# The last group's closing steps become a fifth stream of the late part, and split pieces are loaded into two buffers

## Chip, cores and metric

One NeuronCore of a Trainium2 chip runs the whole program. The metric is the device time of one execution in microseconds; less is better. PE is the matmul engine (TensorE), DVE the vector engine, ACT the scalar engine, POOL is GpSimd, and SP is the engine whose queue issues nearly all DMAs of this kernel.

## What is computed

A small vision tower on 64 images of 25 tokens (5 x 5 patches of 80 x 80 pixels), 192 wide: patch embedding, a linear attention block, an attention block with a mixture of experts, a causal attention block, and a second attention block with a mixture of experts. Cut to what the change touches, the end of the linear attention block, and what follows:

```python
out = out.transpose(1, 3, 0, 2, 4).reshape(b, n, G * INNER)        # 3072 wide
fused = gelu(_ln(out @ Wf + bf, gf, betaf))                         # 768 wide
h = h + fused @ Wo + bo                                             # 192 wide
# then: h + ffn(layernorm(h)): attention, top-2 of 8 experts, in float32
for e in range(E):
    he = gelu(t @ w1[e].T + b1[e]); ye = he @ w2[e].T + b2[e]
    out = out + cw[:, e:e + 1] * ye
```

## The kernel before

**Two parts.** The 1600 tokens are 16 tiles (4 images, padded to 128 rows each), taken as 4 groups of 4 tiles. The linear part makes one pass for each group (`lin_passes`; `lin_pe`, `lin_act`, `lin_dve`, `lin_pool`, `lin_sp` are the parts of each engine). The late part then runs everything else. Engines work through their own instructions in order and wait on semaphores.

**A pass** makes queries, their layer norm and the attention (24 chunks), and ends in the fuse phase: `out @ Wf` in 24 pieces (`fuse_piece`, line 1581), 18 matmuls of 400 columns each, the weights split into float16 high and low parts. `load_wf` (SP) brings a piece of weights, `split_wf_act` and `split_wf_dve` split it. The phase ends with the copy of the last sixth to `y768` (ACT, line 949), behind which ACT begins the next pass with the first gelu of the queries (line 874).

**The tail** of a group is the layer norm over 768, gelu and `Wo`: mean (PE, line 1555), center (DVE, 1136), square (ACT, 856), variance (PE, 1560), standard deviation (ACT, 859), reciprocal and scale (DVE, 1140 and 1143), six gelus (ACT, 864) and, for each of 4 tiles, a product with `Wo` (PE, 1546) and two adds into `hid` (DVE, 1128 and 1130; the second counts `hid_done`). The tail of group i is woven into pass i+1. That of group 3 runs by itself (`last_tail`), and all engines wait for `hid_done` of 16 tiles before the late part.

**Split pieces.** Beside the passes, the weights of the experts are split into float16 halves and written to DRAM (`split_w`): 16 pieces (`STAGES`) a pass. A piece is loaded by SP into `stage` (`stage_load`, line 600), copied by ACT into the high half of `stage16` (816), subtracted by DVE into the low half (1070), and stored by SP (`stage_store`, 609; 612 for the bias row). There is one `stage` and one `stage16`, so that the next load is issued behind a piece's store. Four pieces stand at the chunks 2, 9, 20 and 21 (`STAGE_AT`), the other 12 behind every second piece of the fuse phase, the last behind the last.

**The late part** has four streams: F (fronts: layer norm, q, v, k of an attention job; norm, ranking and routing of the experts), S (scores, softmax, projection of a job), B (the blocks of the experts) and G (gathers). Strings in `MERGE` give each engine's order by hand. The first steps are F for groups 0 and 1 (turn, q, v, k), S for both, then `m_stats`, `m_norm`, `m_turn`, `m_rank` of both, `route` 0, and only then the first blocks of B. `m_norm` of ACT (line 1019) writes the float16 rows of a group into the tile `rows`; SP stores them to `token_x` (`sp_rows_out`, 677). There is one `rows`, so ACT's `m_norm` of group 1 waits for the store of group 0 (`rows_out`).

**SP** issues 11 loads for the late part behind the last fuse piece, then experts 0 to 3, waits for `hid_done`, and issues the rest and experts 4 to 7. Only behind these does it come to `sp_rows_out`. An expert is three loads (`sp_expert`, 655).

## Time and profile before

| | |
|---|---|
| median of 3 runs | 1960.8 us (1959.88 to 1964.26) |
| the profiled execution's own time | 1962.0 us |
| its span, first to last instruction | 1960.1 us |
| PE / DVE / ACT / POOL busy | 85% / 54% / 50% / 24% |
| mean granted clock of PE | 0.906 of 2.4 GHz |
| chain that ended last | PE 53%, DVE 11%, issue 11%, DMA 10%, ACT 8% |

The busy share is a mean over two parts with different limits. The chain that ended last is read backwards from the end: what released each step. In it "DMA stage<-w" and "DMA stage<-b", the loads of the split pieces, hold 5% and 3%. In the profile, a time is counted from the first instruction. A granted clock of 1.0 is 2.4 GHz, of 0.5 is 1.2 GHz.

### The profile page before, as it was taken

The numbers are of one execution on the slowest core, as the hardware profiler recorded it, in microseconds if no ns is written. First come the engines' busy times: TensorE is split into PE (matmuls) and PEld (weight loads), VectorE is DVE, ScalarE is ACT, GpSimd is POOL, SyncE is SP. The second block draws the span as 40 slices with busy tenths as digits, with TensorE's granted clock in tenths as the row PEclk, the third lists the DMA queues.
The fourth block names the chain that finished last, engine by engine and source line by source line (L and its number), as shares of the span: only waits on it lengthen the run. The fifth ranks groups of instructions, "written<-read, shape, count | busy, mean of one in ns | idle before, by whom it ended". The sixth has DMA issues, their size and how long they took to land.

```text
span 1960.1 us, 39866 instructions
## 1 busy us (share of the span) xinstructions
PE 1661.3 (85%) x14852; PEld 1169.8 (60%) x14852; DVE 1050.2 (54%) x2041; ACT 977.2 (50%) x2084; POOL 473.4 (24%) x506
## 2 busy tenths in 40 slices
PE   6979998899979899898997575699889957998693
PEld 6637653467534675445753444588767855877672
DVE  4448643676535774456832266475257765776201
ACT  3468545685356763467732121365345634655341
POOL 0101100011000210001100111445543444454854
PEclk9979998999989999898998675699889977999797
DMA  6410262101631006400065600011120261001312
GB/s 218 135 33 2 66 209 79 37 2 43 207 105 37 2 10 206 137 25 13 2 180 153 171 1 16 17 34 38 50 53 18 72 185 37 22 18 42 84 38 59
DMA packets 78955, 139.99 MB, mean 71 GB/s; under 512 B 10824, under 2 KB 46096, under 8 KB 78512
## 3 DMA queue, kind: packets, MB, share of 16 engines
q1 hardware_dynamic: 70896, 120.56, 20.7%
q0 software_dynamic: 6912, 14.16, 3.2%
q8 instruction: 128, 2.10, 0.5%
q10 hardware_dynamic: 960, 2.69, 0.5%
q14 instruction: 59, 0.48, 0.1%
HBM read 105.82 MB, written 31.56 MB: 70 GB/s over the span
## 4 chain that ended last, share of the span: by engine, by line
PE 53%; DVE 11%; issue 11%; DMA 10%; ACT 8%; POOL 4%; SPq 3%; POOLq 0%; ACTq 0%; DVEq 0%
PE bank L1876 7%; PE psum_s L1888 5%; DMA stage<-w 5%; PE bank L1595 4%; PE psum_s L1605 4%; DMA stage<-b 3%; PE psum_o L1789 3%; PE psum_s L1637 2%; PE psum_o L1697 2%; DVE stage L1070 2%; PE psum_o L1656 2%; PE psum_s L1729 2%; POOL yg L795 2%; PE psum_o L1778 2%; PE bank L1671 2%
## 5 line engine op out<-in xcount | busy, mean ns | idle before, releaser
L1876 PE MATMUL bank<-xb,experts 96*128 96x128 f16 (+1 forms) x2880 | 219.5, 227 | 1.6 <-ACT arrival L1052 1.1
L782 POOL TENSOR_TENSOR arrival<-arrival 128x384 f16<-128x384 f32 x160 | 150.6, 949 | 263.6 <-ACT arrival L1052 263.0
L1876 PEld LDWEIGHTS bank<-xb,experts 96*128 (+3 forms) x2880 | 189.2, 100 | 27.9 <-issue 9.9
L1888 PE MATMUL psum_s<-experts,arrival 128*128 (+1 forms) x1440 | 142.0, 255 | 10.2 <-POOL arrival L782 8.0
L1581 PE MATMUL bank<-feat,wf_high 128*128 128x400 f16 x576 | 144.6, 333 | 0.0
L1581 PE MATMUL psum_s<-feat,wf_high 128*128 128x400 f16 x576 | 144.5, 332 | 0.0
L1188 DVE RECIPROCAL rec<-denb 128x200 f32<-128x200 f32 x96 | 133.7, 1393 | 12.1 <-ACT denb L899 12.1
L726 POOL TENSOR_TENSOR scor<-scor,rec 128x200 f32<-128x200 f32 x96 | 58.5, 610 | 334.5 <-DVE rec L1188 334.5
L816 ACT ACTIVATE stage<-stage 97x768 f16<-97x768 f32 (+1 forms) x64 | 48.6, 759 | 175.4 <-DMA stage<-w 110.5
L1888 PEld LDWEIGHTS psum_s<-experts,arrival 128*128 128x128 f16 x1440 | 119.7, 101 | 26.2 <-issue 14.8
L1050 ACT ACTIVATE arrival<-bank 128x384 f16<-128x384 f32 x160 | 79.0, 494 | 106.1 <-PE bank L1876 82.9
L1158 DVE COPY feat<-psum_s 128x400 f32<-128x400 f32 x96 | 54.9, 573 | 143.3 <-PE psum_s L1605 143.2
L1070 DVE SCALAR_TENSOR_TENSOR stage<-stage 97x768 f16<-97x768 f32 (+1 forms) x64 | 54.8, 856 | 142.8 <-ACT stage L816 142.8
L1605 PE MATMUL psum_s<-gq,center_sb 128*128 128x400 f32 x192 | 89.6, 550 | 43.7 <-ACT gq L874 43.7
L1320 DVE STREAM_TRANSPOSE pT<-pr 32x384 f32<-32x384 f32 x192 | 109.2, 569 | 21.4 <-PE psum_o L1778 19.1
L714 POOL TENSOR_TENSOR pool_junk<-half 128x1 f32<-128x1 f32 x4 | 1.1, 267 | 482.9 <-PE psum_o L1546 439.0
L1117 DVE SCALAR_TENSOR_TENSOR wf_low<-wf_new,wf_high 128x768 f16<-128x768 f32 x96 | 92.3, 987 | 33.0 <-ACT wf_high L849 32.5
L849 ACT ACTIVATE wf_high<-wf_new 128x768 f16<-128x768 f32 x96 | 77.7, 835 | 58.7 <-PE bank L1581 23.6
L1489 DVE SCALAR_TENSOR_TENSOR hid<-yg,share,hid 128x192 f32<-128x192 f32 x32 | 14.9, 466 | 170.1 <-DMA yg<-sorted_y,place 170.1
L1595 PE MATMUL bank<-xT,wqt_high 96*128 96x400 f16 x384 | 103.4, 351 | 1.7 <-issue 1.1
L1581 PE MATMUL psum_s<-feat,wf_low 128*128 128x400 f16 x288 | 95.8, 332 | 0.0
L1581 PE MATMUL bank<-feat,wf_low 128*128 128x400 f16 x288 | 95.8, 332 | 0.0
(266 smaller groups left out, 3866.6 us busy)
## 6 DMA issues: line engine op xcount, KB each, us to landing
wf_new<-wf SPq DMA_DIRECT2D x96, 384.0 KB, 4.2
stage<-w SPq DMA_DIRECT2D x64, 288.0 KB
split_w<-stage SPq DMA_DIRECT2D x64, 288.0 KB
experts<-split_w SPq DMA_DIRECT2D x32, 576.0 KB
sorted_y<-arrival SPq DMA_DIRECT2D x80, 96.0 KB
patch_t<-patches SPq DMA_DIRECT2D x16, 384.0 KB, 4.0
token_x<-rows_or_spots SPq DMA_DIRECT2D x8, 384.0 KB, 2.6
feat<-wqT ACTq DMA_DIRECT2D x2, 1152.0 KB, 14.8
```

The lines of the kernel that those rows point to most:

```text
L782: pool.tensor_tensor(he[B % 2][1][:, 3 * j:3 * j + 3, :], geluf[j].rearrange("p (m n) -> p m n", n=128), he[B % 2][0][:, 3 * j:3 * j + 3, ...
L849: act.activation(wf16[0][:, q % SLOTS, :, :], wf_new[:, q % SLOTS, :, :], ACT.Copy, scale=W_SCALE)\
L1050: act.activation(he[B % 2][0][:, 3 * j:3 * j + 3, :].rearrange("p m n -> p (m n)"), PB[j][:, 0:3 * 128], ACT.Gelu, scale=1 / W_SCALE)
L1070: dve.scalar_tensor_tensor(stage16[0:rows_, 1, 0:size], stage[0:rows_, 0:size], W_SCALE, stage16[0:rows_, 0, 0:size], ALU.mult, ALU.subtra ...
L1117: dve.scalar_tensor_tensor(wf16[1][:, q % SLOTS, :, :], wf_new[:, q % SLOTS, :, :], W_SCALE, wf16[0][:, q % SLOTS, :, :], ALU.mult, ALU.su ...
L1188: dve.reciprocal(rec[:, 2 * QQ * (n % 2):2 * QQ * (n % 2) + 2 * QQ], denb[:, n % 2, 0:2 * QQ])\
L1320: last = dve.transpose(pT[32 * b:32 * b + 32, :, 32 * b:32 * b + 32], pr[32 * b:32 * b + 32, t, :, :])
L1581: last = pe.matmul(PB[WF_BANKS[m % 2]][:, 0:TOK], wf16[a][:, q % SLOTS, c % QC, :], out16[b][:, c, :], start=(c == 0 and r == 0), stop=(c ...
L1595: last = pe.matmul(PB[s % 2][:, 0:TOK], wqt[a][:, k, s, :], compact(x16[b][:, k, :]), start=(k == 0 and r == 0), stop=(k == KC - 1 and r = ...
L1605: pe.matmul(PB[2 + c % 2][:, 0:TOK], center[:, :], gq[:, c % 2, :], start=True, stop=True)\
L1876: last = pe.matmul(PB[j][:, 128 * m:128 * m + 128], experts[0:FC + k, weight_cols(B, at, 128)], xb[B % 2][0:FC + k, KC * x + k, :], start= ...
L1888: last = pe.matmul(PB[2][:, 0:D], he[B % 2][x][:, m, :], experts[:, weight_cols(B, at, D)], start=(m == 0 and r == 0), stop=(m == FM - 1 a ...
```

## The change

**Closing steps as a stream T.** `last_tail` and the waits for 16 tiles at the head of the late part are gone. The steps of group 3's tail (mean, center, square, var, std, rec, scale, 6 gelus, 4 of `last`) are a fifth stream in `MERGE`; their sums use other banks of PSUM (3, 0 and 1). Each group's first layer norm waits for its own 4 tiles of `hid_done`. The order of the other streams is rewritten too. POOL's fills for the late part are behind the fourth fuse piece of the last pass.

**Buffers.** Tiles of the linear part which the tail reads now lie first, under the space of experts 0 to 4. Now 12, these loads are issued one behind each fuse piece from 6 on (`late_load`). Behind the passes SP issues experts 5 to 7, waits for `hid_done` of 16 tiles, issues experts 0 to 4 and then comes to the rows.

**Two buffers for pieces.** `stage` is doubled, loads are issued two pieces ahead; `stage16` stays single. The early pieces stand at the chunks 1, 4, 8, 20 and 23, so that 11 are left for the fuse phase and none behind its last two pieces.

```diff
-FIRST_EXPERTS = 4
+FIRST_EXPERTS = 5
+LATE_AT = 6
...
-        STAGE_AT = [2, 9, 20, 21]
+        STAGE_AT = [1, 4, 8, 20, 23]
...
-            return EARLY_STAGES + p // 2 if p % 2 else None
+            return EARLY_STAGES + p // 2 if p % 2 and EARLY_STAGES + p // 2 < STAGES else None
...
-        stage = sb("stage", [128, KC * FF // 2], lin)
+        stage = sb("stage", [128, 2, KC * FF // 2], lin)
...
+        def closing():
+
+            return [("mean",), ("center",), ("square",), ("var",), ("std",), ("rec",), ("scale",)] \
+                + [("gelu", m) for m in range(WM)] + [("last", t) for t in range(GT)]
...
-            pe=("FFFFSSFFFSFSSSSSSSSSFFSSSFSFSSSSFFFFFFBFBBFBFBBFBBBBSBBSFBBFBFBSFSSBBBSBSBSBSBSBSBBBSBBBBFFBBBSBSBSBBFSFSBSSBS"
+            pe=("TFFTFFSSTFTTFSFSSFSSSSSSSTFFSSSSFSFSSSFFFFFFBFBBFBFBBFBBBBSBBSBFBBFBBBFSBFSSBBBSBSBSSBBSBSBBBSBBBBBFBFSBBSBBSB"
...
                 for s in range(EARLY_STAGES):
                     stage_store(i, s)
-                    stage_load(i, s + 1)
+                    stage_load(i, s + 2)
...
+                    if not front and p >= LATE_AT and p - LATE_AT < LATE_LOADS:
+                        late_load(p - LATE_AT)
...
-            lin_passes(pe, lin_pe)
-            last_tail(tail_pe)
+            lin_passes(pe, lin_pe)
...
             sp.wait_ge(stage_out, stage_count(GROUPS, 0))
+            sp.wait_ge(wf_used, GROUPS * PIECES)
+            for e in range(FIRST_EXPERTS, E):
+                sp_expert(0, e)
...
+            sp.wait_ge(hid_done, TILES)
             for e in range(FIRST_EXPERTS):
                 sp_expert(0, e)
-            sp.wait_ge(hid_done, TILES)
...
             def stats_dve(v):
                 n, g = JOBS[v]
+                if n == 0:
+                    dve.wait_ge(hid_done, GT * (g + 1))
```

PE behind the last fuse matmul, before (`upos` and `uneg` hold `y768` and its squares, `patch_t` the gelu's result, `xn` the normed rows of group 0):

```order
L1581 MATMUL psum_s<-feat,wf_low 128x400
L1555 MATMUL psum_o<-upos,mean_sb 128x400 [waits wf_free]
L1555 MATMUL psum_o<-upos,mean_sb 128x400 x5
L1560 MATMUL psum_o<-uneg,mean_sb 128x400 [waits ysq_done]
L1560 MATMUL psum_o<-uneg,mean_sb 128x400 x5
L1546 MATMUL psum_o<-wo_sb,patch_t 128x192 [waits fused_done]
L1546 MATMUL psum_o<-wo_sb,patch_t 128x192 x11
```

The whole tail stands here by itself, ahead of anything of the late part. And now, on the same engine, from the first projection (q) of group 0, which stands behind the mean and the transposes of `xn`:

```order
L1765 MATMUL psum_s<-xTa,qkv_w 96x400 [waits f_xT]
L1765 MATMUL psum_s<-xTa,qkv_w 96x400
L1765 MATMUL psum_o<-xTa,qkv_w 96x400 x2
L1597 MATMUL psum_s<-uneg,mean_sb 128x400 [waits ysq_done]
L1597 MATMUL psum_s<-uneg,mean_sb 128x400 x5
L1782 MATMUL psum_s<-qkv_w,xTa 128x192 [waits f_q]
L1782 MATMUL psum_s<-qkv_w,xTa 128x192 x3
L1782 MATMUL psum_o<-qkv_w,xTa 128x192 x4
L1765 MATMUL psum_s<-xTa,qkv_w 96x400 [waits f_v]
```

The variance (L1597, L1560 before) has moved between q and v of group 0; the products with `Wo` come behind the scores.

DVE at `m_stats` of group 1, before:

```order
L1337 BN_STATS mstats<-xres 128x6 [waits s_y]
L1337 BN_STATS mstats<-xres 128x6 x3
L1341 BN_AGGR mmv<-mstats 128x2 [waits m_chain]
L1341 BN_AGGR mmv<-mstats 128x2 x3
L1344 TENSOR_SCALAR mve<-mmv 128x4 [waits m_chain]
L1350 TENSOR_SCALAR mxn<-xres,mmv,mrstd 128x192 [waits m_rs]
L1350 TENSOR_SCALAR mxn<-xres,mmv,mrstd 128x192 x3
```

The norm of group 1 (L1350) follows its statistics directly. And now, in the same place:

```order
L1362 BN_STATS mstats<-xres 128x6 [waits s_y]
L1362 BN_STATS mstats<-xres 128x6 x3
L1366 BN_AGGR mmv<-mstats 128x2 [waits m_chain]
L1366 BN_AGGR mmv<-mstats 128x2 x3
L1369 TENSOR_SCALAR mve<-mmv 128x4 [waits m_chain]
L1152 TENSOR_TENSOR hid<-hid,bank 128x192 [waits z_ready]
L1154 TENSOR_TENSOR hid<-hid,bob 128x192 [waits z_added]
L1375 TENSOR_SCALAR mxn<-xres,mmv,mrstd 128x192 [waits m_rs]
```

The adds of the sixteenth tile (L1152, L1154), which complete `hid_done`, stand here.

SP ahead of the rows, now: the last loads that stand ahead of the wait for `hid_done`, and the first behind it.

```order
L680 DMA qkv_w<-a_qkv 96x1152
L681 DMA proj_w<-a_proj 128x576
L682 DMA v_b<-a_vb 128x192
L670 DMA experts<-split_w 96x2x1536 [waits hid_done]
L670 DMA experts<-split_b 1x2x1536
L670 DMA experts<-split_w 128x2x1152
```

This group of three loads stands five times (experts 0 to 4), and the store of the rows of group 0 (L692) behind the fifteenth; before, the loads behind `hid_done` were those of experts 4 to 7 and six others.

## Rows read from the trace of the kernel before

**Rows 1.** Stretches: us, busy (count) of PE, PEld, DVE, ACT, POOL; PEclk, DMA share, GB/s.

```profile
221.40:296.30 74.90, 74.90 (x452) 43.74 (x451) 34.74 (x54) 28.98 (x43) 1.63 (x2) 1.00 0.62 185
302.00:312.00 10.00, 5.52 (x12) 2.74 (x13) 1.78 (x3) 5.08 (x8) 0.00 (x0) 0.51 0.44 152
```

**Rows 2.** Timeline: start, us, engine, line, operation; [idle before <-releaser]; end of the last group.

```profile
1051.57 0.33 PE L1581 MATMUL psum_s<-feat,wf_low 128*128 128x400 f16 x1
...
1060.45 0.58 ACT L949 ACTIVATE upos<-psum_s,fcol 128x400 f32<-128x400 f32 x1
...
1061.08 7.10 PE L1555 MATMUL psum_o<-upos,mean_sb 128*128 128x400 f32 x12 [9.17 <-ACT upos L949]
...
1079.81 2.65 DVE L1140 RECIPROCAL rec<-scor 128x400 f32<-128x400 f32 x1 [8.95 <-ACT scor L859]
...
1107.52 0.42 PE L1722 MATMUL psum_s<-ident_sb,xn 128*96 128x128 f32 x1 [7.96 <-issue]
```

**Rows 3.** Chain that ended last (start, us, what): first border between two passes.

```profile
304.54 1.28 ACT L874
...
306.48 1.70 PE psum_s L1605 x2
308.18 2.00 PE bank L1595 x6
...
316.05 1.07 PE bank L1595 x6
317.12 0.67 PE psum_s L1605 x2
...
333.83 4.23 PE psum_o L1560 x12
```

**Rows 4.** Waits of PE (us in total, times, longest), at 215:310 and at 362:400.

```profile
PE psum_s L1605 <- ACT gq L874: 8.1, 1, 8.1
...
PE psum_s L1605 <- ACT gq L874: 1.6, 1, 1.6
```

**Rows 5.** Chain that ended last: one split piece in the last fuse phase.

```profile
1014.13 0.85 ACT stage L816
...
1015.01 0.97 DVE stage L1070
...
1016.67 0.66 SPq L612
...
1017.80 3.93 DMA stage<-b
```

**Rows 6.** DMAs by line: out<-in, queue, count, KB each, median us from issue to landing.

```profile
experts<-split_w SPq DMA_DIRECT2D x32, 576.0 KB
...
token_x<-rows_or_spots SPq DMA_DIRECT2D x8, 384.0 KB, 2.6
...
slot_mask_sb<-slot_mask SPq DMA_DIRECT2D x1, 2.0 KB, 18.5
```

**Rows 7.** Stretches, columns as in rows 1: while SP's queue loads experts 0 to 3.

```profile
1067.30:1075.30 8.00, 3.02 (x7) 1.49 (x6) 2.65 (x1) 2.20 (x1) 0.00 (x0) 0.89 0.87 231
1075.30:1087.00 11.70, 3.84 (x9) 1.65 (x7) 5.31 (x2) 3.69 (x5) 0.00 (x0) 0.79 0.96 256
```

**Rows 8.** Stretches of L1729 (twice), L1746: PE, PEld busy, PEclk, DMA, GB/s.

```profile
1107.50:1132.70 25.20, 10.47 (x16) 4.03 (x16) 0.57 0.75 177
1154.00:1160.00 6.00, 2.95 (x8) 1.21 (x8) 0.88 0.01 3
1107.50:1132.70 25.20, 5.49 (x16) 4.98 (x16) 0.57 0.75 177
```

**Rows 9.** Timeline: first scores; `m_stats` of group 1; the rows of group 1.

```profile
1132.70 2.23 PE L1767 MATMUL psum_o<-kexp,qT 96*32 96x150 f32 x32 [3.52 <-DVE kexp L1282]
...
1205.53 1.14 DVE L1337 BATCH_NORM_STATS2 mstats<-xres 128x6 f32<-128x192 f32 x4
...
1214.10 0.84 ACT L1019 ACTIVATE rows_or_spots<-mxn 128x768 f16<-128x768 f32 x1 [10.29 <-POOL mxn L767]
```

More of the change, by code:

```diff
@@ L189, in build @@
         late = ExitStack()
+        experts = sb("experts", [128, E * EXPERT], late, F16)
+        arrival = [sb(f"arrival{a}", [128, KC * FF], late) for a in range(2)]
+        kexp = sb("kexp", [FC, H, TOK], late)
+        xTa = sb("xTa", [FC, KC, PAD], late)
         xres = sb("xres", [128, RES_GROUPS * GT, D], late)
         mxn = sb("mxn", [128, GT, D], late)
-        experts = sb("experts", [128, E * EXPERT], late, F16)
-        arrival = [sb(f"arrival{a}", [128, KC * FF], late) for a in range(2)]
         qk_b = sb("qk_b", [FC, 2, KC], late)
@@ L315, in build @@
         a2_in = sem("a2_in")
-        stage_in, stage_high, stage_low, stage_out = map(sem, ("stage_in", "stage_high", "stage_low", "stage_out"))
+        stage_in = [sem(f"stage_in{a}") for a in range(2)]
+        stage_high, stage_low, stage_out = map(sem, ("stage_high", "stage_low", "stage_out"))
         expert_in = [sem(f"expert_in{e}") for e in range(E)]
@@ L812, in stage_act @@
                 e, half_, name, rows_, size = stage_piece(s)
-                act.wait_ge(stage_in, stage_count(i, s + 1))
+                act.wait_ge(stage_in[s % 2], stage_loaded(i, s))
                 if not isinstance(i, int) or i or s:
                     act.wait_ge(stage_out, stage_count(i, s))
-                act.activation(stage16[0:rows_, 0, 0:size], stage[0:rows_, 0:size], ACT.Copy, scale=W_SCALE).then_inc(stage_high, 1)
+                act.activation(stage16[0:rows_, 0, 0:size], stage[0:rows_, s % 2, 0:size], ACT.Copy, scale=W_SCALE).then_inc(stage_high, 1)
             act.dma_start(ident[:, :], dram["ident"][:, :]).then_inc(ident_in, 16)
@@ L890, in lin_act @@
                 act.wait_ge(rstd_full, i + 1)
-                act.activation(rstd16[0:2 * CHUNKS, :], qrstd[:, :], ACT.Copy, scale=RSTD_SCALE).then_inc(rstd_high, 1)
+                act.activation(rstd16[0:2 * CHUNKS, :], qrstd, ACT.Copy, scale=RSTD_SCALE).then_inc(rstd_high, 1)
                 for c in range(LIN_STEPS):
@@ L1492, in gather_dve, with last_center_dve, last_rec_dve, last_scale_dve @@
                     .then_inc(c_done, 1)
-            dve.wait_ge(hid_done, TILES)
+            def last_center_dve():
+                tail_dve(GROUPS - 1, TAIL["center"], GT, LAST_SUMS, LAST_OUT)
+            def last_rec_dve():
+                tail_dve(GROUPS - 1, TAIL["rec"])
+            def last_scale_dve():
+                tail_dve(GROUPS - 1, TAIL["scale"])
+            def last_out_dve(t):
+                out_dve(GROUPS - 1, t, LAST_OUT)
             dve.wait_ge(late_in, 16 * LATE_LOADS)
@@ L1500, in _ @@
                               head_mask[:, :].unsqueeze(1).to_broadcast([FC, KC, HPC]), ALU.mult).then_inc(key_bias_set, 1)
-            each_step("dve", dict(stats=stats_dve, spread=spread_dve, norm=norm_dve, v=v_dve, keys=keys_dve, score=score_dve,
+            each_step("dve", dict(center=last_center_dve, rec=last_rec_dve, scale=last_scale_dve, last=last_out_dve,
+                           stats=stats_dve, spread=spread_dve, norm=norm_dve, v=v_dve, keys=keys_dve, score=score_dve,
                            soft=soft_dve, pT=pT_dve, proj=proj_dve, m_stats=m_stats_dve, m_norm=m_norm_dve, m_turn=m_turn_dve,
@@ L1545, in out_pe, with tail_pe @@
                 for m in range(WM):
-                    last = pe.matmul(PB[6 + t % 2][:, 0:D], fused[:, m, 128 * t:128 * t + 128], wo[:, m, :],
+                    last = pe.matmul(PB[first + t % 2][:, 0:D], fused[:, m, 128 * t:128 * t + 128], wo[:, m, :],
                                      start=(m == 0), stop=(m == WM - 1))
                 last.then_inc(z_ready, 1)
-            def tail_pe(i, s, outs=GT):
+            def tail_pe(i, s, outs=GT, sums=5, first=6):
                 if s == TAIL["mean"]:
@@ L1554, in tail_pe @@
                     for m in range(WM):
-                        last = pe.matmul(PB[5][:, 0:TOK], mean768[:, :], y768[:, m, :], start=(m == 0), stop=(m == WM - 1))
+                        last = pe.matmul(PB[sums][:, 0:TOK], mean768[:, :], y768[:, m, :], start=(m == 0), stop=(m == WM - 1))
                     last.then_inc(mean_ready, 1)
@@ L1559, in tail_pe @@
                     for m in range(WM):
-                        last = pe.matmul(PB[5][:, 0:TOK], mean768[:, :], ysq[:, m, :], start=(m == 0), stop=(m == WM - 1))
+                        last = pe.matmul(PB[sums][:, 0:TOK], mean768[:, :], ysq[:, m, :], start=(m == 0), stop=(m == WM - 1))
                     last.then_inc(yvar_ready, 1)
```

183 lines of the change are left out of this document (97 added, 86 removed).

## The prediction

> **What bounds the kernel now.** I read the chain that ended last first, since it says what the end hangs on; then the stretches, which give each stage its own limit; then, at the places the chain points to, the timeline and the waits. Three things are to be seen there.
>
> In the fuse phase PE is the bound: 452 matmuls fill 74.90 of 74.90 us at a clock of 1.00 [rows 1], so 0.166 us each and 2.98 us for a piece of 18. The split pieces, which the chain names most often, cost nothing there. They cost at its end. The last piece stands on ACT ahead of the copy to `y768` and of the next pass's first gelu, and PE waits 8.1 us for that gelu [rows 4]. The waits at the other two borders have the same row, with 8.3 and 8.1 us. The clock then stands at 0.51 [rows 1]: the same six query matmuls take 2.00 us there and 1.07 us somewhat later, two of L1605 1.70 and 0.67 us [rows 3].
>
> Behind the fourth pass nothing covers the tail. The last fuse matmul ends at 1051.90 (E from here on), PE waits 9.17 us for ACT, and group 0's first transposes start at 1107.52 [rows 2], 55.6 us behind E.
>
> From there to the first blocks of the experts the late part is a chain of short steps: first scores at E+80.8, `m_stats` of group 1 at E+153.6, its rows on ACT at E+162.2 [rows 9]. What starts that chain earlier should end the kernel earlier.
>
> **The borders between passes (3).** With two `stage` buffers the load leaves the round of a piece. What remains is the single `stage16`: ACT 0.85, DVE 0.97, two store issues of at most 0.66 [rows 5], and the landing of the store, which the trace does not show; the nearest row is the store of 384 KB to `token_x`, 2.6 us [rows 6]. That is 5.7 us for the slower kind of piece, against 5.97 us for two fuse pieces: PE stays the bound, and the last piece, behind fuse piece 21, is done before E. ACT then has behind E one weight split (it stands there before as well; 0.84, taken as that of a piece), the copy 0.58 [rows 2], the table load 1.28 [rows 3] and a gelu of about 0.6, in sum 3.3 us. PE has two products of queries to do, 2 x 1.07. So 1.2 us of the wait remain and 6.9 go. If the long wait goes, so should the slow stretch behind it: (1.70 - 0.67) + (2.00 - 1.07) = 2.0, and as much again as 0.6 for the next two of L1605, 2.6 us. 3 x 9.5 = **28.5 us**.
>
> **Chunk 21 (4 passes).** Piece 4 waited there for its load, and PE 1.6 us for ACT [rows 4]. The load now comes many chunks early. The piece moved to chunk 23 puts one ACT copy (0.7) ahead of the last square. 4 x 0.9 = **3.6 us**.
>
> **From E to the first scores.** The norm of group 0 needs tiles that have long been there, so `xn` waits for PE. ACT's copy 0.6, the mean 4.23 (its twin, the variance, in a full-speed pass [rows 3]): transposes at E+4.9. From transposes to scores it was 25.2 us [rows 2, 9], of which the projections of q, v and k were 10.47 + 5.49 = 16.0 at a clock of 0.57 [rows 8]. Out of a full fuse phase with gaps of a few us I take them at full speed, 2.95 each as the one that ran at a clock of 0.88 [rows 8], 8.9 in all: 18.1 us. Added: the variance, 4.23, of which about 1.1 lies beside ACT's copy of q; and 0.4 by which the reciprocal, 2.65 [rows 2], outlasts v's matmuls on DVE. The center lies beside the transposes, the scale beside k's matmuls, the gelus beside the scores. First scores at E + 4.9 + 18.1 + 3.1 + 0.4 = E+26.5; before, E+80.8. **54.3 us.**
>
> **From the scores to `m_stats` of group 1**, 72.8 us before [rows 9]. Added to it: three products with `Wo` on PE, 2 us each by the four that follow each other in the trace's tail, their adds on DVE, 0.75 each, and ACT's copy for group 1 that now waits behind an exponential, 2.5: 10.7 us if nothing covers them. Against it: the projections of group 1 at full speed throughout, 5.4, and other PE steps, up to 6. I take 0, since both ends rest on the same clock; ends -6 and +11 for the range. So `m_stats` of group 1 at E+99.3.
>
> **The rows, a new wait.** This is the one loss I expect, and it stands on SP. The sixteenth `hid_done` is counted by DVE right behind the statistics of group 1, about 2.5 us after they begin. SP waits for it with experts 0 to 4 and all its later work queued behind, the store of group 0's rows first. That is 15 issues at 0.66, 9.9 us; and 5 x 2 x 576 KB = 5.9 MB [rows 6], which the queue moved at 231 and then 256 GB/s with the DMA engines 0.87 and 0.96 busy [rows 7]: 23.9 us. A 2 KB load behind larger ones took 18.5 us [rows 6], so I let the rows go behind all of that, and land 2.6 us later, 26.5 us after `hid_done`, 29.0 after `m_stats` began. ACT's `m_norm` of group 1 waits for that landing; it began 8.6 us after `m_stats` [rows 9]. Behind ACT wait DVE's low half, PE's ranking, and through the routing the first block. 20.4 us later, less 1.2 for transposes that are done meanwhile: **-19.2 us**. Before, the experts came 80 us ahead of the rows and nobody waited.
>
> The Trainium skill bears on this in DMA: Bandwidth & Descriptors, section "Queues, rings and completion order": descriptors of one ring start in order, but completion is not first in, first out for an issuing engine. Its first half gives the 26.5 us, its second, taken by itself, the second rival below; no run here has yet shown which.
>
> **What is free.** The 12 late loads go between fuse loads, with the DMA engines 0.62 busy [rows 1]; POOL's fills move into the last fuse phase, where POOL has 1.63 us of work; if either collided, PE would show a wait in a fuse phase that has none. The rewritten order behind the first block I cannot price from this trace and take as 0, ends -8 and +8.
>
> **Sum**, against the profiled execution's own 1962.0: 28.5 + 3.6 + 54.3 + 0 - 19.2 = 67.2, so 1894.8. The median lies 1.2 below that execution: **1893 us**.
>
> **Rivals.**
> 1. The forecast: 1893.
> 2. The rows slip between the experts' loads and wait for the issues alone: 9.9 + 0.66 + 2.6 = 13.2 after `hid_done`, 15.7 after `m_stats`, 7.1 late instead of 20.4. For it: the rows are spread over all 16 engines like the experts. Against it: the 18.5 us of 2 KB. 13 us better, 1880.
> 3. The closing steps do not hide: 11 us on the path of scores and softmax, where DVE is the busier engine. 1904.
> 4. The change does not do what it says: the single `stage16` holds a round above 6 us (a store that lands in 3 us or more does that for the slower kind), the last piece is late again, and the borders keep their waits: +28.5, and 8.5 of the 9.17 at the last one. 1930.
> 5. Slower than before: SP waits in order for each store, with the fuse weights' loads behind it. If the round grows so long that the four pieces of lead (12 us) run out, PE starves at 11 rounds a pass. On top of rival 4 the kernel is slower than before when 4 x (11 x (round - 5.97) - 12) exceeds 31, that is from a round of 7.8 us; 9 us would give 1930 + 85 = 2015. For it: loads and stores of the pieces now overlap with 384 KB weight loads. Against it: the DMA engines are 0.62 busy, and the round with the load in it has not starved PE.
>
> **How the numbers follow.** Forecast 0.56, rival 2 0.15, rival 3 0.14, rival 4 0.09, rival 5 0.03, and 0.03 for an outcome still better than rival 2. The forecast with its ends runs from 1879 to 1912, which takes in rivals 2 and 3; downwards a better clock and the unpriced order can add to rival 2, so I go to 1872. Rivals 4 and 5 and the tails, some 0.2, are left out. A difference of 0.2% is about what a measurement of this kernel can tell from none; only rival 5, and part of rival 4 if the late order lost much too, come near that: faster 0.95, same 0.02, slower 0.03.
>
> **What would show it.** Right: the wait of L1605's kind at the borders near 1 us, and no stretch at half the clock there; first transposes 5 us behind the last fuse matmul and first scores some 26; ACT's `m_norm` of group 1 ending a wait of about 20 us for the store of rows, right behind 20 us of a full DMA queue. Wrong: a fuse phase in which PE waits, borders that keep 8 us, or `m_norm` of group 1 released by POOL as before.

## The result: 1867.7 us, and where the 95 us came from

The changed kernel takes 1867.7 us in the median of four executions (1865.4 to 1871.1), beside 1962.5 us for the kernel before on the same chip (four executions, 1959.9 to 1968.7). The ratio is 0.951, with a 95% interval of 0.949 to 0.954. The forecast was 1893 us with a range of 1872 to 1912: the direction was right, and the time lies 4 us below the range. The profiled execution of the changed kernel took 1868.75 us, with a span of 1866.9, against 1962.0 and 1960.1.

From the page of the kernel before, and then from that of the changed one: the busy time of each engine, and the shares of the chain that ended last.

```profile
PE 1661.3 (85%) x14852; PEld 1169.8 (60%) x14852; DVE 1050.2 (54%) x2041; ACT 977.2 (50%) x2084; POOL 473.4 (24%) x506
...
PE 53%; DVE 11%; issue 11%; DMA 10%; ACT 8%; POOL 4%; SPq 3%; POOLq 0%; ACTq 0%; DVEq 0%
```

```profile
PE 1620.9 (87%) x14852; PEld 1148.2 (62%) x14852; DVE 1053.8 (56%) x2041; ACT 981.1 (53%) x2084; POOL 470.4 (25%) x506
...
PE 74%; DVE 10%; ACT 5%; issue 5%; DMA 3%; POOL 3%; SPq 1%; POOLq 0%; DVEq 0%; ACTq 0%
```

The same 14852 matmuls were busy 40.4 us less, at a mean granted clock of 0.930 instead of 0.906 (1661.3 x 0.906 and 1620.9 x 0.930 are 1505 and 1507, the same work). So 40 of the 93 us of span are matmuls that took less time, since fewer of them ran at the lower of the clock's two levels (1.2 GHz), and the other 53 are time in which PE had stood still. The chain now hangs on PE (74% instead of 53%) and hardly on DMA.

The span is best split at five points that both timelines show: the end of the last fuse matmul (E), the first scores, the statistics of the rows of group 1 (`m_stats`), the first matmul of a block (`up`), and the end. The table gives the length of each stretch, and what the prediction had said of the change in it.

| stretch | before, us | after, us | change | forecast |
|---|---|---|---|---|
| start to E | 1051.9 | 1016.1 | -35.8 | -32.1 |
| E to first scores | 80.8 | 25.2 | -55.6 | -54.3 |
| first scores to `m_stats` of group 1 | 72.8 | 67.5 | -5.3 | 0 (-6 to +11) |
| `m_stats` of group 1 to first block | 42.0 | 62.5 | +20.5 | +19.2 |
| first block to the end | 712.5 | 695.6 | -16.9 | 0 (-8 to +8) |

The first two lines and the fourth, which hold the borders, chunk 21, the tail and the rows, came out within 4 us each. The third gained 5.3 us where 0 had been taken, inside its ends. Only the last line lies outside its ends, with 16.9 us where 8 had been allowed; it had not been priced.

**The borders.** The stretches of one fuse phase and of the 10 us behind it (columns as in rows 1), and PE's wait at that border:

```profile
216.00:290.60 74.60, 74.60 (x452) 43.57 (x450) 36.93 (x56) 31.44 (x45) 1.62 (x2) 1.00 0.67 199
290.60:300.60 10.00, 8.75 (x36) 4.71 (x35) 3.46 (x5) 6.72 (x11) 0.00 (x0) 1.00 0.43 123
```

```profile
PE psum_s L1642 <- ACT gq L891: 1.2, 1, 1.2
```

The fuse phase is as full as before [rows 1]. Behind it the wait of 8.1 us [rows 4] has become 1.2, as forecast, and the clock is 1.00 where a stretch at 0.51 stood [rows 1]. PE's waits at the other two borders:

```profile
PE psum_s L1642 <- ACT gq L891: 2.9, 1, 2.9
```

```profile
PE psum_s L1642 <- ACT gq L891: 1.3, 1, 1.3
```

The three waits together, 24.5 us before, are 5.4 us now, where 3 x 1.2 = 3.6 had been forecast.

**The tail.** PE's timeline from the last fuse matmul to the first scores, only the first row of each kind:

```profile
1015.73 0.33 PE L1618 MATMUL psum_s<-feat,wf_low 128*128 128x400 f16 x1
1016.84 4.27 PE L1592 MATMUL psum_s<-upos,mean_sb 128*128 128x400 f32 x12 [0.78 <-ACT upos L966]
1020.94 0.27 PE L1758 MATMUL psum_s<-ident_sb,xn 128*96 128x128 f32 x1
...
1023.57 1.60 PE L1765 MATMUL psum_s<-xTa,qkv_w 96*96 96x400 f32 x4 [1.59 <-ACT xTa L984]
...
1026.36 4.19 PE L1597 MATMUL psum_s<-uneg,mean_sb 128*128 128x400 f32 x12
...
1041.27 2.17 PE L1803 MATMUL psum_o<-kexp,qT 96*32 96x150 f32 x32 [3.52 <-DVE kexp L1307]
```

The wait for ACT's copy is 0.78 instead of 9.17 [rows 2]. The transposes start at E+4.9 and the scores at E+25.2, where 4.9 and 26.5 had been worked out. The variance (L1597) stands beside the projections, and these run at the full clock: 1.60 for four matmuls.

**The rows.** DVE at the statistics of group 1, then SP's issues (first and last of the fifteen, and the store of the rows of group 0), then ACT's write of the rows of group 1, and the two stretches in which the experts arrive:

```profile
1108.78 1.14 DVE L1362 BATCH_NORM_STATS2 mstats<-xres 128x6 f32<-128x192 f32 x4
...
1110.82 0.36 DVE L1154 TENSOR_TENSOR hid<-hid,bob 128x192 f32<-128x192 f32 x1
```

```profile
1111.20 0.60 SPq L670 DMA_DIRECT2D experts<-split_w  x1
...
1120.88 0.57 SPq L670 DMA_DIRECT2D experts<-split_w  x1
1121.50 1.03 SPq L692 DMA_DIRECT2D token_x<-rows_or_spots  x1
```

```profile
1138.49 0.84 ACT L1035 ACTIVATE rows_or_spots<-mxn 128x768 f16<-128x768 f32 x1 [31.44 <-DMA token_x<-rows_or_spots]
```

```profile
1111.00:1121.00 10.00, 1.94 (x8) 1.45 (x8) 2.29 (x6) 0.00 (x0) 4.87 (x3) 0.50 0.84 198
1121.00:1137.50 16.50, 0.00 (x0) 0.00 (x0) 0.00 (x0) 0.00 (x0) 0.00 (x0) 0.50 1.04 259
```

The sixteenth `hid_done` comes 2.4 us after `m_stats` began. The issues take 10.3 us, the store follows, and ACT writes the second rows 29.7 us after `m_stats`, where 29.0 had been forecast and 8.6 stood before [rows 9]. For 16.5 us no compute engine does anything, while the queue moves 259 GB/s.

**The late part.** From 1169.5 us, 2 us ahead of the first block, to the end TensorE's 7119 matmuls were busy 590.6 us at a clock of 0.92, and PE was idle for 106.8; the row stands below, beside the experiment that it is compared with.

### The profile page after: what moved, and what is told of

It reads as the page before. It is cut to its first block, busy times and chain, and to the rows that moved or that the text cites. A ratio compares the mean times of both kernels' runs of the same rounds, so it can differ in the third digit from the quotient of the medians.

```text
span 1866.9 us, 39851 instructions
## 1 busy us (share of the span) xinstructions
PE 1620.9 (87%) x14852; PEld 1148.2 (62%) x14852; DVE 1053.8 (56%) x2041; ACT 981.1 (53%) x2084; POOL 470.4 (25%) x506
## 4 chain that ended last, share of the span: by engine, by line
PE 74%; DVE 10%; ACT 5%; issue 5%; DMA 3%; POOL 3%; SPq 1%; POOLq 0%; DVEq 0%; ACTq 0%
PE bank L1914 8%; PE bank L1618 8%; PE psum_s L1618 8%; PE psum_s L1926 5%; PE bank L1632 5%; PE psum_s L1674 3%; PE psum_s L1642 3%; PE psum_o L1734 3%; PE psum_o L1693 3%; PE bank L1708 2%; PE psum_s L1708 2%; PE psum_o L1823 2%; PE psum_s L1765 2%; PE psum_o L1814 2%; PE psum_o L1765 2%
## 5 line engine op out<-in xcount | busy, mean ns | idle before, releaser
L866 ACT ACTIVATE wf_high<-wf_new 128x768 f16<-128x768 f32 x96 | 80.8, 842 | 156.2 <-PE psum_s L1618 72.9
L1618 PE MATMUL bank<-feat,wf_high 128*128 128x400 f16 x576 | 144.6, 333 | 0.0
L1618 PE MATMUL psum_s<-feat,wf_high 128*128 128x400 f16 x576 | 144.5, 332 | 0.0
L1642 PE MATMUL psum_s<-gq,center_sb 128*128 128x400 f32 x192 | 84.8, 523 | 17.7 <-ACT gq L891 17.7
L1618 PE MATMUL bank<-feat,wf_low 128*128 128x400 f16 x288 | 95.8, 332 | 0.0
L1618 PE MATMUL psum_s<-feat,wf_low 128*128 128x400 f16 x288 | 95.8, 332 | 0.0
L1205 DVE TENSOR_TENSOR feat<-psum_o,feat 128x200 f16<-128x200 f32 x192 | 61.1, 361 | 55.8 <-ACT feat L956 55.8
L956 ACT ACTIVATE feat<-psum_o 128x200 f16<-128x200 f32 x192 | 56.0, 360 | 68.2 <-PE psum_o L1734 68.2
```

Source lines behind the costliest of these rows:

```text
L866: act.activation(wf16[0][:, q % SLOTS, :, :], wf_new[:, q % SLOTS, :, :], ACT.Copy, scale=W_SCALE)\
L1618: last = pe.matmul(PB[WF_BANKS[m % 2]][:, 0:TOK], wf16[a][:, q % SLOTS, c % QC, :], out16[b][:, c, :], start=(c == 0 and r == 0), stop=(c ...
L1642: pe.matmul(PB[2 + c % 2][:, 0:TOK], center[:, :], gq[:, c % 2, :], start=True, stop=True)\
```

## The experiments

The kernel before took 1958.2 us beside e1, e2, e3 and e5, 1961.2 beside e6, e4, h1 and h3, and 1957.8 beside b1, n4 and e8; ratios are to these. The table gives the medians, and splits the profiled executions at the same five points.

| kernel | median, us | E | to scores | to `m_stats` | to first block | to the end |
|---|---|---|---|---|---|---|
| before | 1962.5 | 1051.9 | 80.8 | 72.8 | 42.0 | 712.5 |
| after | 1867.7 | 1016.1 | 25.2 | 67.5 | 62.5 | 695.6 |
| e1_last3_early | 1851.6 | 1021.7 | 27.9 | 71.1 | 42.6 | 696.2 |
| e6_rows_first | 1854.8 | 1016.3 | 25.2 | 67.5 | 43.8 | 700.4 |
| e8_both | 1850.7 | 1016.4 | 25.2 | 66.9 | 42.7 | 697.5 |
| e2_old_order | 1892.7 | 1015.7 | 25.2 | 74.5 | 63.6 | 711.2 |
| h1_new_till_r0 | 1888.9 | 1016.7 | 25.2 | 67.5 | 62.1 | 716.8 |
| h3_new_till_r2 | 1880.3 | 1019.3 | 27.9 | 65.8 | 60.0 | 704.9 |
| b1_order_alone | 1939.3 | 1056.5 | 75.2 | 65.6 | 42.1 | 698.0 |
| n4_pool_old_order | 1915.8 | 1016.8 | 25.2 | 67.5 | 61.4 | 743.5 |
| e3_passes_alone | 1911.4 | 1015.9 | 65.3 | 71.3 | 42.1 | 713.1 |
| e4_old_places | 1882.2 | 1025.8 | 26.8 | 65.8 | 62.0 | 698.5 |
| e5_closing_first | 1898.7 | 1019.5 | 69.3 | 64.9 | 42.6 | 700.9 |

One reading has to come first. E lies between 1015.7 and 1021.7 in kernels whose passes are the same (after, e1, e2, e6, e8, h1, h3, n4, e5). So a single execution's E carries some 6 us that no edit made, and the stretches behind E are the better measure of an edit there.

### Is the stall on the rows what it looks like?

Three kernels. In the first, the T that stands for the last closing step moves on DVE from behind `m_stats` of group 1 to behind the softmax of job 1 (first line of DVE's string):

```diff
-            dve=("FFFTTFTFFFSFSTSSTTSFSSSSSFSFSFSSSFFSSFSSSFSSFTFFFFFFFFFFFFFFSFSSSFSFSSSSSSFSFSSSFFSSFSSSFSSFFFFFFFFGGGGFFFGGGF"
+            dve=('FFFTTFTFFFSFSTSSTTSFSSSSSFSFSFSSTSFFSSFSSSFSSFFFFFFFFFFFFFFFSFSSSFSFSSSSSSFSFSSSFFSSFSSSFSSFFFFFFFFGGGGFFFGGGF'
```

> The changed kernel with one step moved on VectorE: the last closing step (the sum of the last group's fourth tile) stands right behind the first softmax of job 1 instead of behind the statistics of m_stats1. In the changed kernel SyncE could issue experts 0 to 4 from 1111 us on, and ACT's write of the second rows waited 31.4 us for the store of the first rows, which had been issued behind those experts. Theory (the stall belongs to the closing step's place on VectorE): the experts are issued from about 1088 us on, the first rows land before 1118, ACT's write of the second rows starts m_stats1 + 9 instead of + 29, and the time falls by 18 to 21 us, to about 1848. Rival (the wait only moves: the rows are next held by the experts' transfers or by the softmax that ends as late as that): the wait shrinks but the first up block starts less than 8 us earlier, time 1860 to 1868.

Measured: 1851.6 us (1847.0 to 1861.2), ratio 0.944 (0.941 to 0.947). The rows of SP and ACT in its profiled execution, which with 1861.2 was the slowest of its four:

```profile
1095.44 0.60 SPq L670 DMA_DIRECT2D experts<-split_w  x1
...
1105.53 2.33 SPq L692 DMA_DIRECT2D token_x<-rows_or_spots  x1
```

```profile
1129.20 0.84 ACT L1035 ACTIVATE rows_or_spots<-mxn 128x768 f16<-128x768 f32 x1 [11.34 <-POOL mxn L782]
```

ACT is released by POOL again, and the stretch from `m_stats` to the first block is 42.6 us instead of 62.5: the stall is gone, 19.9 us of it, and the median is 16 us lower (the forecast was 18 to 21; by the ratios, 0.944 against 0.951, it is 15, and by the ends of e1's interval 9 to 21). The rival, by which the wait only moves, falls.

The second leaves DVE alone and changes SP's order:

```diff
-            sp.wait_ge(hid_done, TILES)
-            for e in range(FIRST_EXPERTS):
-                sp_expert(0, e)
...
             def sp_rows_out(u):
...
+                if u == 0:
+                    sp.wait_ge(hid_done, TILES)
+                    for e in range(FIRST_EXPERTS):
+                        sp_expert(0, e)
```

> The changed kernel with one thing moved on SyncE: it issues the store of the first rows first and only then waits for the sixteenth tile and issues experts 0 to 4; VectorE's order stays, so the experts still cannot be issued before 1111 us. Theory (two things made the stall: SyncE's wait, and the transfers of the experts ahead of the rows on the DMA queue): ACT writes the second rows at m_stats1 + 9 instead of + 29, but now the store of the second rows is issued behind the experts and lands about 20 us after they were issued, at m_stats1 + 30 to + 34, so that the first gather and the first up block come only 4 to 10 us earlier: time 1858 to 1864. Rival (only SyncE's wait made the stall, the queue lets the rows pass): up block 20 us earlier, time 1846 to 1850.

Measured: 1854.8 us (1852.5 to 1859.0), ratio 0.946 (0.944 to 0.949). That lies between what the two theories gave, and both were wrong in part. SP, then ACT, then POOL's first gather, then the time from issue to landing over all stores and gathers of rows (the longest is the second store's):

```profile
1091.23 0.39 SPq L688 DMA_DIRECT2D token_x<-rows_or_spots  x1
1111.46 0.60 SPq L670 DMA_DIRECT2D experts<-split_w  x1
...
1121.88 1.09 SPq L688 DMA_DIRECT2D token_x<-rows_or_spots  x1
```

```profile
1117.61 0.84 ACT L1035 ACTIVATE rows_or_spots<-mxn 128x768 f16<-128x768 f32 x1 [10.30 <-POOL mxn L782]
```

```profile
1144.99 1.22 POOL L794 DMA_INDIRECT arrival<-token_x,token  x1 [27.42 <-DVE token L1502]
```

```profile
DMA to landing us min/median/max: 2.6/3.3/17.9
```

The queue did hold the second store as the theory said: issued at 1121.88 and, at the longest landing, done at 1139.8. But the first gather waits for the routing on DVE (`token`), which comes at 1145. The held store is covered by 5 us of routing, so nearly the whole stall goes (43.8 instead of 62.5). What hurt in the changed kernel was that the *first* rows were held, since ACT and with it the routing stood behind their landing. The third kernel has both edits:

> The changed kernel with both cures of the stall: the last closing step early on VectorE, and the store of the first rows ahead of experts 0 to 4 on SyncE. Theory (each alone has taken the whole stall away, since the store of the second rows is hidden behind the routing steps): no further gain, 1847 to 1855. Rival (the second rows' store, which lands 17.9 us after its issue where it stands behind the experts, was holding the first gather): 1840 to 1846.

Measured: 1850.7 us (1845.0 to 1858.5, five executions), ratio 0.946 (0.943 to 0.948), and 42.7 us from `m_stats` to the first block. No further gain. These three kernels are faster than both the kernel before and the changed one; among themselves the measurement cannot rank them.

### What is the rewritten order of the late steps worth?

The changed kernel, with `MERGE` of the kernel before and the closing steps put behind the same steps of F and S as in the changed one. Here the first line of PE's string:

```diff
-            pe=("TFFTFFSSTFTTFSFSSFSSSSSSSTFFSSSSFSFSSSFFFFFFBFBBFBFBBFBBBBSBBSBFBBFBBBFSBFSSBBBSBSBSSBBSBSBBBSBBBBBFBFSBBSBBSB"
+            pe=('TFFTFFSSTFTTFFSFSSSSSSSSSTFFSSSFSFSSSSFFFFFFBFBBFBFBBFBBBBSBBSFBBFBFBSFSSBBBSBSBSBSBSBSBBBSBBBBFFBBBSBSBSBBFSF'
```

> The changed kernel with the late steps of all engines in the order of the kernel before; the closing steps of the last group stand behind the same attention and front steps as in the changed kernel. Theory (the rewritten order of the late steps is worth what my forecast had put at 0, with ends of 8): from the first up block to the end it takes 713 us as before instead of 698, and the time is 1880 to 1886. Rival (the order is worth nothing, the 15 us come from the state in which the late part is entered: weights loaded earlier, a clock that is not low): 1864 to 1872.

Measured: 1892.7 us (1891.9 to 1896.1), ratio 0.966 (0.964 to 0.969): 25 us slower than the changed kernel, and 7 us above the upper end of the theory, which had counted only the part from the first block on. From the first block to the end it takes 711.2 us, as before (712.5), and from the scores to `m_stats` 74.5 (before 72.8). So both of the last gains of the first table are the order's: 7.0 and 15.6 us. The stretch from 2 us ahead of the first block to the end, in the changed kernel and in this one:

```profile
1169.50:1866.90 697.40, 590.60 (x7119) 491.77 (x7117) 371.52 (x814) 343.71 (x688) 355.09 (x352) 0.92 0.20 54
```

```profile
1177.00:1890.00 713.00, 597.99 (x7119) 499.62 (x7118) 369.74 (x814) 344.29 (x688) 360.22 (x352) 0.90 0.20 52
```

The same 7119 matmuls: 7.4 us of the 15.6 are matmuls at a higher clock (0.92 against 0.90), 8.2 are idle time of PE. The other part of the question is whether the order does this by itself. The kernel before, with the new order and nothing else (first line of POOL's string; PE, ACT, DVE and SP likewise, without the T steps):

```diff
-            pool=("FFFFFFFFBBFFBBBBBBBBFFBBBBBBBBBBBBBFBFBBBBBBBBBBBFBBBFBBBBBBBBBBBBBBBBBBBBBBBBBBGGBBBGGBBBGGFFBBBGGBBBBBBBFFBB"
+            pool=("FFFFFFFFBBFFBBBBBBBBFFBBBBBBBBBBBBBFBBBBFBBBBBBBBBBFBBBFBBBBBBBBBBBBBBBBBBBBBBBBGGBBBGGBBBGGFFBBBGGBBBBBBFFBBB"
```

> The kernel before with the late steps of every engine in the changed kernel's order, without the closing steps, which stay ahead of them in one block; buffers and loads as before. Theory (the order is worth its 23 to 25 us by itself, whatever stands ahead of it): 5 to 7 us less from first scores to m_stats1, 15 to 17 us less from the first up block to the end, and 1933 to 1940. Rival (the order gains only together with the woven closing steps and the earlier loads, which the old order could not use): 1950 or more.

Measured: 1939.3 us (1935.3 to 1939.9), ratio 0.990 (0.988 to 0.992). The time lies inside what the theory gave, and far below the rival's; but against the kernel before as it ran beside it (1957.8) the gain is 18.5 us, 1%, and not 23 to 25. The stretches: 65.6 and 698.0 us, that is 7.2 and 14.5 us less than before, 21.7 in all. (E comes 4.6 us later in that execution, and the way from there to the scores is 5.6 us shorter; the two nearly cancel, and no run says why.) Most of the order's gain does not need the fifth stream or the new loads.

Where in the late part? Two mixtures, with the new order up to a step of the routing and the old one behind it; first up to R0 (first line of PE's string):

```diff
-            pe=("TFFTFFSSTFTTFSFSSFSSSSSSSTFFSSSSFSFSSSFFFFFFBFBBFBFBBFBBBBSBBSBFBBFBBBFSBFSSBBBSBSBSSBBSBSBBBSBBBBBFBFSBBSBBSB"
+            pe=('TFFTFFSSTFTTFSFSSFSSSSSSSTFFSSSSFSFSSSFFFFFFBFBBFBFBBFBBBBSBBSFBBFBFBSFSSBBBSBSBSBSBSBSBBBSBBBBFFBBBSBSBSBBFSF'
```

> The changed kernel with the new order of the late steps up to the routing step R0 (the first sorting of the tokens of groups 0 and 1) on every engine, and behind it the order of the kernel before. Theory (each stretch keeps its own gain: 6 us from first scores to m_stats1, 12 us from R0 to R2, 4 us behind): 1884 to 1890. Rival (the new order gains only as a whole): 1892 or more.

Measured: 1888.9 us (1885.3 to 1891.5). The time is the theory's, its reason only in part: the 7 us ahead of `m_stats` are kept (67.5, as in the changed kernel), but from the first block on it takes 716.8 us, 5.6 more than with the old order throughout (e2), which separate gains do not give. Then up to R2 (third line of PE's string):

```diff
-                  "SFBFBBFBSFSSBBSSBSSBSBSBBSBBFBBFBSSSFSSFSSBSBBSBBSBBBBFBBFBBSBBSBSBSSBBSSBSBBBBBFFFFFFFFFFBFBBFBBBSBBSBBBBFBBF"
+                'SFBFBBFBSFSSBBSSBSSBSBSBBSBBFBBFBSSSFSSFSSBSBBSBBSBBBBFBBFBBSBBSBSBSSBBSSBSBBBBBFFFFFFFFFFBFBBFBBBSBBSFBBFBFBS'
```

> The changed kernel with the new order of the late steps up to the routing step R2 on every engine, and behind it the order of the kernel before. Theory (each stretch keeps its own gain, most of it ahead of R2): 1870 to 1876. Rival (most of the 25 us of the order lies behind R2, in the last blocks and the last combination): 1880 or more.

Measured: 1880.3 us (1876.0 to 1884.3), 4 us above the upper end of the theory and at the edge of the rival. Of its profiled execution 5.9 us stand ahead of the scores (E 1019.3 and 27.9 to the scores), where the two kernels are the same; from the first block on it takes 9.3 us more than the changed kernel. So of the 21.2 us by which h1 is slower there, some 12 belong to the stretch from R0 to R2 and some 9 to what follows, where I had guessed 12 and 4. (With the old order throughout, in e2, that stretch loses 15.6 and not 21.2; a mixture can cost something of its own, and the two are not told apart here.) How the first part is made is seen in the stretches between the routing steps, the changed kernel first (R0 to R1, R1 to R2), then the kernel with the old order:

```profile
1162.00:1311.00 149.00, 139.05 (x1702) 117.14 (x1698) 78.51 (x188) 83.70 (x168) 80.73 (x76) 0.95 0.13 32
1311.00:1529.00 218.00, 179.96 (x2147) 149.99 (x2147) 143.48 (x312) 102.81 (x200) 105.75 (x103) 0.91 0.31 83
```

```profile
1170.00:1308.00 138.00, 127.14 (x1520) 108.92 (x1517) 78.57 (x188) 76.66 (x151) 75.64 (x70) 0.91 0.13 32
1308.00:1548.00 240.00, 199.44 (x2324) 165.72 (x2320) 141.80 (x312) 110.83 (x218) 112.19 (x109) 0.90 0.28 77
```

Some 180 matmuls of the blocks have moved from behind R1 to ahead of it (1702 against 1520, 2147 against 2324). The first stretch gets 11 us longer and the second 22 us shorter.

The last of these asks whether one engine's order carries the gain: the changed kernel with GpSimd's string of the kernel before, the other four engines' new.

```diff
-            pool=("FFFFFFFFBBFFBBBBBBBBFFBBBBBBBBBBBBBFBBBBFBBBBBBBBBBFBBBFBBBBBBBBBBBBBBBBBBBBBBBBGGBBBGGBBBGGFFBBBGGBBBBBBFFBBB"
+            pool=('FFFFFFFFBBFFBBBBBBBBFFBBBBBBBBBBBBBFBFBBBBBBBBBBBFBBBFBBBBBBBBBBBBBBBBBBBBBBBBBBGGBBBGGBBBGGFFBBBGGBBBBBBBFFBB'
```

> The changed kernel with GpSimd alone in the order of the kernel before; in it the gathers of the first combination stand 17 to 30 places earlier between the blocks' own steps. Theory (TensorE's waits for GpSimd's share of the blocks, 8.1 us with the old order on all engines and 4.2 us with the new one, are GpSimd's part of the gain): 1870 to 1874. Rival 1 (GpSimd's order is worth nothing): 1865 to 1869. Rival 2 (it is the main part of the 25 us): 1880 or more.

Measured: 1915.8 us (1913.1 to 1916.4), ratio 0.978 (0.976 to 0.980). This is 48 us slower than the changed kernel and 23 us slower than the old order on all engines. Rival 2's "1880 or more" takes the number in, but none of the three said that one engine's old order could cost more than that of all five. Waits in its late part (us in total, times, longest), one of POOL's and two of PE's, and then the same three in the changed kernel:

```profile
POOL arstd L755 <- DVE ave L1267: 34.5, 4, 17.2
```

```profile
PE psum_s L1892 <- DMA arrival<-token_x,token: 21.0, 5, 10.5
...
PE psum_s L1926 <- POOL arrival L799: 16.3, 9, 5.3
```

```profile
POOL arstd L755 <- DVE ave L1267: 12.4, 5, 4.1
```

```profile
PE psum_s L1892 <- DMA arrival<-token_x,token: 12.1, 5, 4.8
...
PE psum_s L1926 <- POOL arrival L799: 4.2, 3, 1.7
```

POOL reaches a norm (L755) long before DVE's new order delivers its input, waits up to 17.2 us there, and the blocks' share and the gathers stand behind it. PE then waits for both, 21 us longer than in the changed kernel (21.0 + 16.3 against 12.1 + 4.2); the rest of the 48 us are other waits and a lower clock, 0.88 from the first block on against 0.92. So the question "how much of the 25 us is GpSimd's" has no answer as I put it: the order of this engine belongs to the orders of the others, and alone in the old order it costs more than the whole plan is worth. The other four engines were not tried alone.

### What do the passes gain by themselves?

The kernel before with two `stage` buffers and the new places of the pieces (to make room, `qrstd` lies in `gq`, as in the changed kernel):

```diff
-        stage = sb("stage", [128, KC * FF // 2], lin)
+        stage = sb("stage", [128, 2, KC * FF // 2], lin)
...
-        STAGE_AT = [2, 9, 20, 21]
+        STAGE_AT = [1, 4, 8, 20, 23]
...
-                        if s + 1 < STAGES:
-                            stage_load(i, s + 1)
+                        if s + 2 < STAGES:
+                            stage_load(i, s + 2)
```

> The kernel before with the two buffers for split pieces, loaded by turns, and the new places of the pieces, and nothing else. Theory (the waits at the borders between the passes go, and the rest of the gain lies behind the passes): the last fuse matmul ends 32 to 36 us earlier and the time falls from 1962 to 1926 to 1930. Rival (the single 16-bit buffer keeps the border waits, and the passes' gain in the changed kernel comes from loads that moved into the last pass): the time falls by less than 10 us, 1952 to 1962.

Measured: 1911.4 us (1908.6 to 1913.7), ratio 0.976 (0.973 to 0.978): 47 us, more than the theory gave. E is 1015.9, 36.0 us earlier, as the theory had it. The rest of the gain, 15.5 us in the profiled execution, lies between E and the first scores. Its rows there, PE's first:

```profile
1016.54 4.30 PE L1561 MATMUL psum_o<-upos,mean_sb 128*128 128x400 f32 x12 [0.68 <-ACT upos L955]
```

```profile
1060.00:1081.00 21.00, 12.51 (x40) 7.20 (x40) 5.48 (x13) 5.35 (x10) 3.97 (x4) 0.80 1.00 227
```

The wait for ACT's copy is 0.68 instead of 9.17 [rows 2], which the prediction had counted within the woven tail and my expectation here had forgotten: 8.5 us. The way from the transposes to the scores is 19.8 us instead of 25.2, at a clock of 0.80 instead of 0.57 [rows 8]: 5.4 more.

The other way round, the changed kernel with the pieces at their old places and both buffers kept:

```diff
-        STAGE_AT = [1, 4, 8, 20, 23]
+        STAGE_AT = [2, 9, 20, 21]
```

> The changed kernel with the split pieces back at their old places (chunks 2, 9, 20 and 21 and twelve places in the fuse phases), both buffers kept. Theory (the second buffer is what removes the border waits, the places only give the loads time): the border waits stay away, and chunk 21 and the last two pieces behind the last fuse matmul cost again 4 to 10 us, 1872 to 1878. Rival (the places alone do it, since the 16-bit buffer is still single): the 8 us waits at the three borders come back, 1892 to 1900.

Measured: 1882.2 us (1871.6 to 1883.6), ratio 0.959 (0.955 to 0.962). That lies between the theory and the rival, 4 us above the theory's upper end. PE's waits at L1642 from 200 us to E, which leaves out the first pass up to its fuse phase, are 16.8 us here, 14.3 in the changed kernel and 38.1 (L1605) in the kernel before:

```profile
PE psum_s L1642 <- ACT gq L891: 16.8, 12, 2.5
```

No wait is longer than 2.5 us (8.3 before): no border wait has come back. So the second buffer removes them without the new places, and the rival falls; the new places without the second buffer were not run. The places may be worth something too: E is 9.7 us later than in the changed kernel, 4.1 later than the latest E of a kernel with the new places. How much of it is the places' and how much the spread of E is left open.

### What does weaving hide?

The changed kernel with its T steps ahead of everything on PE, ACT and DVE:

```diff
-            dve=("FFFTTFTFFFSFSTSSTTSFSSSSSFSFSFSSSFFSSFSSSFSSFTFFFFFFFFFFFFFFSFSSSFSFSSSSSSFSFSSSFFSSFSSSFSSFFFFFFFFGGGGFFFGGGF"
+            dve=('TTTTTTTFFFFFFFSFSSSSFSSSSSFSFSFSSSFFSSFSSSFSSFFFFFFFFFFFFFFFSFSSSFSFSSSSSSFSFSSSFFSSFSSSFSSFFFFFFFFGGGGFFFGGGF'
```

> The changed kernel with the closing steps of the last group ahead of all late steps on TensorE, ScalarE and VectorE instead of woven between them; buffers, loads and the order of the rest stay. Theory (weaving hides about 30 us of closing steps, and costs the 20 us of the stall on the rows, since the closing then ends late): first scores at E + 55 instead of E + 25, ACT's write of the second rows at m_stats1 + 9 instead of + 29, and a time 5 to 15 us above the changed kernel, 1873 to 1883. Rival (the 54 us between the last fuse matmul and the first scores came from the earlier loads and memsets, not from weaving): the first scores stay within E + 35, and with the stall gone the time falls to 1855 to 1862.

Measured: 1898.7 us (1896.5 to 1899.4), ratio 0.969 (0.966 to 0.971). The direction is the theory's, and the stall on the rows is gone as it said (42.6 us from `m_stats` to the first block). The size is not: the first scores come at E+69.3, and weaving hides 44.1 us, not 30. Two stretches of this kernel, then the one in which the changed kernel does the same, but for the products with `Wo`, which come later there:

```profile
1019.10:1058.00 38.90, 22.34 (x75) 16.12 (x72) 10.88 (x12) 8.47 (x10) 0.00 (x0) 0.78 0.42 113
1058.00:1088.70 30.70, 18.72 (x40) 10.61 (x40) 7.36 (x23) 5.70 (x11) 5.81 (x5) 0.57 0.82 193
```

```profile
1016.00:1041.20 25.20, 17.74 (x65) 10.46 (x64) 12.46 (x13) 9.14 (x14) 3.17 (x4) 1.00 0.66 174
```

One after the other the two chains leave PE waiting (busy for 41.1 of 69.6 us), and the clock is 0.78 and 0.57. Side by side they fill each other's gaps (17.7 of 25.2 us), and it is 1.00. The products with `Wo` come behind the scores and cost little there: the way from the scores to `m_stats` is 64.9 us without them and 67.5 with them.

## Why the prediction was off

**Borders and chunk 21: right in mechanism, 3.7 us too small in sum.** The three waits of L1605's kind fell from 24.5 to 5.4 us (forecast 3.6), and the slow stretch behind the first went. From 200 us to E the waits of this kind fell by 38.1 - 14.3 = 23.8 us. The time from one fuse phase to the next, by the first and last matmuls of L1581 and L1618, became shorter by 10.5, 9.1 and 11.0 us, 30.6 in all, where 28.5 and three times 0.9 had been counted. What was missed is the first pass: 0.9 us had been counted there, and its fuse phase begins 5.2 us earlier (at 216.2 instead of 221.4). The chunks between 130 and 160 us have part in it, before and after, at a clock of 0.69 and 0.77:

```profile
130.00:160.00 30.00, 22.17 (x184) 12.46 (x184) 17.47 (x26) 21.39 (x52) 1.84 (x3) 0.69 0.01 1
```

```profile
130.00:160.00 30.00, 22.84 (x239) 15.57 (x239) 18.30 (x30) 22.65 (x62) 3.04 (x5) 0.77 0.03 9
```

**E to the first scores: right**, 55.6 for 54.3. The two assumptions that carried it, full clock out of the fuse phase and closing steps beside the projections, both show in rows. The late loads between the last fuse pieces, taken as free, were: E is 1015.9 without them (e3) and 1016.1 with them. Experiment e5 says why the stretch had to be counted as a whole: most of it is not the work that is hidden but the waits and the clock that two separate chains have.

**First scores to `m_stats`: inside its ends, not at 0.** Its two ends were 10.7 us for closing steps that nothing covers and 6 for other PE steps. The closing steps were nearly covered: with the old order (e2) they make the stretch 1.7 us longer, 74.5 against 72.8. The new order gains 7 us here, as e2 and b1 show, and for that the sum had no term.

**The rows: right**, +20.5 for +19.2. The forecast let the store of the rows wait for all of the experts' transfers, and it landed 16.9 us after its issue, the longest time of all stores and gathers of rows:

```profile
DMA to landing us min/median/max: 2.6/3.0/16.9
```

With that rival 2, by which the rows slip between and ACT starts 15.7 us after `m_stats`, is excluded: ACT started 29.7 us after it. The Trainium skill (DMA: Bandwidth & Descriptors, section "Queues, rings and completion order") says that each ring takes its descriptors in order and that completion is not first in, first out for an issuing engine. The landing 16.9 us after the issue agrees with the first half; no row shows the order of the descriptors themselves. Rivals 3, 4 and 5 did not occur: the closing steps hid, and the borders lost their waits.

**The late order: the step that failed.** "The rewritten order behind the first block I cannot price from this trace and take as 0, ends -8 and +8." It gained 15.6 of the 16.9 us there, by the stretches of e2, and 7.0 ahead of `m_stats`, where the sum had not counted it at all; by e2's time both are worth 25 us, and on the kernel before (b1) 18.5 by the time and 21.7 by the stretches. That is the distance between 1893 and 1867.7: e2, which lacks the order and has all the rest, takes 1892.7. (That it comes so near to 1893 is in part luck. Its five stretches miss the forecast by -4.1, -1.3, +1.7, +2.4 and -1.3 us, which partly cancel.) The ends were the mistake more than the middle: they were not worked out from a row, and a bound could have been. PE stood idle for 117 us of the 714 between the first block and the end of the kernel before, and its clock was 0.91 there:

```profile
1245.60:1960.00 714.40, 597.82 (x7119) 496.95 (x7118) 368.73 (x814) 343.85 (x688) 358.25 (x352) 0.91 0.20 52
```

That is what a new order has to win from: the idle time, and what the clock below 1.00 costs, by an estimate from this row 0.09 x 597.82, some 54 us. Both are large beside 8. The changed kernel won 9.8 us of the idle time and 7.2 of the busy time (its row stands beside e2). How much of such a bound an order wins, no row of the kernel before tells; that an end of 15 in place of 8 would have taken the range down to 1865, and so held the result, is known only now.

## What to carry to other kernels

A rewritten order of a merged schedule is an edit with a price of its own, even where every step in it stays: bound it by the idle time of the busiest engine in the stretch that it covers and by what a low clock costs there (about half of the gain came from each), not by a round number, and test it alone on the old kernel (b1 here). Orders of several engines that were made together should be changed together: GpSimd's left old alone cost 48 us, the old order on all five 25. Where a step is moved late because its result seems unimportant, look for who counts it: here a sum of 0.7 us on DVE held 5.9 MB of loads and, behind them in the same queue, the store for which the next stage waited; moving it back gave 16 us.
